# A fused decoder layer on one core: softmax maxima computed 13 steps ahead in place of 10, several loads and the row of maxima issued from ScalarE's DMA queue, and the query jobs moved inside a unit

## The chip, the core and the metric

The kernel runs on one core of one Trainium2 chip. The metric is the device time of one execution in microseconds (us). Before the change it is 1456.58 us, the median of three runs (1452.56 to 1457.45).

The engines named below: TensorE (PE; its weight loads are shown as PEld), VectorE (DVE), ScalarE (ACT), GpSimd (POOL) and SyncE (SP), which only issues DMAs. An engine works through its own list of instructions strictly in order and waits at semaphores.

## The reference

One post-norm decoder layer in float32 for a batch of 2 with 1024 tokens each of width 512: self-attention with 16 query heads of width 32 over 4 shared key/value heads, masked cross-attention with 16 heads onto 2048 context tokens each, and an expert stage in which every token goes through the one expert (of 8) that its router rates highest. After each part: add the input and layer-norm.

```python
attn = softmax(einsum('bghnd,bhsd->bghns', q, k) * 32 ** -0.5)
x = layernorm(x + einsum('bghns,bhsd->bghnd', attn, v) @ wo.T + bo)
scores = where(mask == 1, -1e9, einsum('bhqd,bhkd->bhqk', Q, K) / sqrt(32))
x = layernorm(x + (softmax(scores) @ V) @ Wo.T + bo)
probs = softmax(x @ router_w + router_b)
y = max(probs) * (x @ expert_w[argmax(probs)] + expert_b[argmax(probs)])
x = layernorm(x + y)
```

## The kernel before

**Steps and units.** The attention work is cut into 160 steps. The first 128 are self-attention: 16 units u of 8 steps, one unit for four query heads and 512 queries, one step c for 128 keys. The last 32 are cross-attention: 16 units of 2 steps. `begin(u)` is a unit's first step, `STEPS[n]` is the pair (u, c) of step n.

In a step TensorE makes four score tiles (`score_tile`, L965; in cross-attention L969 and L971), ScalarE turns each into probabilities with one exponential (`exps`, L826), and TensorE multiplies the step before with the values (`products`, L987). GpSimd adds the probabilities of two steps (`pair_sum`, L695), and every second step TensorE sums those over the keys (`sums`, L997). Three banks of PSUM hold score tiles, so TensorE can be at most three tiles ahead of ScalarE.

**The maxima.** A softmax needs the maximum of each query's scores before its first exponential. The kernel computes the scores a second time, transposed, on TensorE (`max_tile`, L946; in cross-attention L951 and L954) and reduces them on VectorE (`max_part`, L1226), four tiles a step, ahead of the unit that needs them: step s makes the group `group_at(s)` of tiles, and eight groups make a unit. When a unit's last group is done, the job `("T", u)`, one step later, transposes the maxima (L1043), ScalarE copies them to `m_row` (L790), and SP issues a DMA of 8 KB (`row_of_maxima`, L356) that lays them as row 96 beside the queries in `qst`. The score tile multiplies that row with a row of -1 in the keys, so the maximum is subtracted in the matmul itself. TensorE therefore waits, at the first step of every unit, for that DMA (`mrow`).

**Jobs.** Smaller pieces of work lie between the steps, in the table that `fillers()` writes: `FILL[n, w]` is what is done in step n, before (w = 0) or after (w = 1) the products. All use one PSUM bank, one after the other. A query job `("Q", v)` projects the queries of unit v, ScalarE and VectorE split them into a high and a low part (`high` L783, `low` L1243), SP stores the three parts to HBM (`store_head`, L327; 3 DMAs of 256 KB), and later loads them back in another layout into one of three slots of `qst` (`load_queries`, L344). `high` waits until the store of the head before last has landed, since there are two buffers. Other jobs are the output projections (`WO`, L1072), the transposes of the normed rows (`TR`, L1079), and keys and values of cross-attention (`CK`, `CV`).

**SP's list.** All DMAs of this part except eight fills of scratch memory (POOL, L666) are issued by SP, in the order of its program: at each step the loads due there, among them a 256 KB piece of the mask (`load_mask`, L363, which waits for ScalarE's sums over an earlier piece), at c = 2 and c = 4 the four short DMAs that turn a unit's sums into reciprocals (`den_sc`, `dcomp`, `rec_sc`, `bc`; L583 to L592, each waiting for the one before), then the row of maxima and the stores of the step's jobs. `bc` is what GpSimd's `scaled` (L689) multiplies the unit's result with.

**The front.** Before step 0 the list `FRONT` projects keys, values and the first three units' queries and makes the first ten groups of maxima. SP issues all loads of weights and of x, then the stores of the first heads; ScalarE's first `high` waits for the three bias loads, of which `bv` is the last in SP's list.

Of the kernel before, what the change touches and what calls it, by code (L numbers as in the profile page):

```python
# [5 lines left out]
F32 = mybir.dt.float32  # L6
# [10 lines left out]
P = 128  # L17
# [50 lines left out]
def slot(s):  # L68
# [11 lines left out]
         ("V", 2), ("g", 4), ("g", 5), ("K", 3), ("g", 6), ("g", 7), ("V", 3), ("T", 0), ("g", 8), ("g", 9)]  # L80
# [3 lines left out]
def fillers():  # L84
# [73 lines left out]
def decoder_layer(nc, x, xT, ctxT, mask, wqT, bq, wkT, bk, wvT, bv, woT, bo,  # L158
                  xwqT, xbq, xwkT, xbk, xwvT, xbv, xwoT, xbo, rw, rb, ew, eb, out):
    with ExitStack() as ctx:  # L160
# [145 lines left out]
        def _(sp):  # L306
# [3 lines left out]
            for dst, src in ((bq_s, bq), (bk_s, bk)):  # L310
                sp.dma_start(dst[:, :], src).then_inc(s["biasq"], 16)
            sp.dma_start(wq[:, :, 0:P], wqT[:, 0:P].rearrange("(k p) n -> p k n", p=P)).then_inc(s["w_q0"], 16)
            sp.dma_start(xt[1], xT_r[:, :, 512:1024]).then_inc(XTS[1], 16)
            sp.dma_start(wq[:, :, P:], wqT[:, P:].rearrange("(k p) n -> p k n", p=P)).then_inc(s["w_q1"], 16)
            sp.dma_start(wkv[:, :, P:], wvT.rearrange("(k p) n -> p k n", p=P)).then_inc(s["w_v"], 16)
            sp.dma_start(bv_s[:, :], bv.broadcast_to([P, P])).then_inc(s["biasq"], 16)
# [37 lines left out]
            def row_of_maxima(v):  # L354
                sp.wait_ge(s["mi_free"], JOB["T", v] + 1)
                sp.dma_start(qst[96:97, v % 3, :, :].rearrange("o h (i t) -> o (h i) t", t=P).bitcast(F32), m_row[:, :].bitcast(F32))\  # L356
                  .then_inc(s["mrow"], 16)

# [32 lines left out]
            for t in range(2, 4):  # L391
                sp.dma_start(xt[t], xT_r[:, :, t * 512:(t + 1) * 512]).then_inc(XTS[t], 16)
            sp.wait_ge(s["consts"], 21)
# [26 lines left out]
            row_of_maxima(0)  # L420
# [88 lines left out]
            for n in range(NSTEP):  # L509
# [48 lines left out]
                if n == BLOCK_STEP:  # L558
                    for r in range(16, 20):
                        load_residual(r)  # L560
                    sp.wait_ge(s["mi_mm"], JOB["WO", 3, 3] + 1)
                    load_expert(0)
                    sp.wait_ge(s["mi_mm"], JOB["Q", 31] + 1)
                    load_expert(1)
                if n == begin(24):
                    sp.wait_ge(s["sc"], 4 * begin(24))
                    load_expert(2)
                if n == begin(25):
                    sp.wait_ge(s["st0"], stored(len(HEADS) - 2))
                    sp.wait_ge(s["st1"], stored(len(HEADS) - 1))  # L570
                    load_expert(3)
# [7 lines left out]
                if u >= 1 and u - 1 <= 14 and n < NSELF + 8:  # L579
                    w = u - 1  # L580
                    if c == 2:
                        sp.wait_ge(s["lev"], w + 1)
                        sp.dma_start(den_sc[w, :].rearrange("(h t) -> h t", h=4), dn[0:P:DH, w % 2, :]).then_inc(s["dn_st"], 16)  # L583
                        sp.wait_ge(s["dn_st"], 16 * w + 16)
                        sp.dma_start(dcomp[:, :], den_sc[w, :].rearrange("(p t) -> p t", p=P)).then_inc(s["dc_ld"], 16)
                    if c == 4:
                        sp.wait_ge(s["rc"], w + 1)
                        sp.dma_start(rec_sc[w, :].rearrange("(p t) -> p t", p=P), rcomp[:, :]).then_inc(s["rc_st"], 16)
                        sp.wait_ge(s["rc_st"], 16 * w + 16)
# [41 lines left out]
        def _(pool):  # L631
# [87 lines left out]
            for n in range(NSTEP + 3):  # L719
# [18 lines left out]
                if 1 <= u <= 15 and c == 6:  # L738
                    scaled(u - 1)
# [28 lines left out]
        def _(act):  # L768
# [760 lines left out]
```

## Time and profile before

| | us |
|---|---|
| median of three runs | 1456.58 |
| the profiled execution | 1453.32 |
| span of its trace | 1451.2 |
| PE busy | 1157.4 (80%) |
| POOL busy | 606.7 (42%) |
| DVE busy | 628.0 (43%) |
| ACT busy | 559.1 (39%) |
| mean granted clock of PE | 0.894 of full speed |

The trace counts from its own start; the execution takes 2.1 us more than its span. The granted clock is 1.00 at 2.4 GHz and 0.5 at 1.2 GHz; means between the two say what part of a stretch was at which level. By time the trace divides into the front (to 117.8 us, where step 0 begins), self-attention (score tiles from 118.4 to 936.8 us), cross-attention (from 940.5 to 1260.0 us) and the expert stage (matmuls from 1353.1 us on).

### The profile page before, as it was taken

To read this page: it belongs to the slowest core of one execution; us is meant where nothing else is said; L and a number is where in the kernel's file an instruction comes from. 1 tells how busy PE (TensorE), PEld (TensorE's weight loads), DVE (VectorE), ACT (ScalarE), POOL (GpSimd) and SP (SyncE) were. 2 spreads that over 40 slices of the span, in tenths; PEclk is the share of its full clock that TensorE was granted. 3 is DMA by queue.
4 is the path that set the end of the run, shared out by engine and by line. 5 is a ranking of instruction groups with operands and counts; after the bars stand their busy time and mean duration, and the time that the engine had idled before them with its cause. 6 is when DMAs were issued, how large, how long until landed. Compare 5 with 4: busy or idle time off the path is not lost.

```text
span 1451.2 us, 15321 instructions
## 1 busy us (share of the span) xinstructions
PE 1157.4 (80%) x5000; PEld 553.7 (38%) x5000; DVE 628.0 (43%) x1092; ACT 559.1 (39%) x1161; POOL 606.7 (42%) x495
## 2 busy tenths in 40 slices
PE   5488888898886878895968997997859989772797
PEld 2344333333432333432344442443324545242343
DVE  0256544454433554433434542254434556332244
ACT  0005655574644534432323453543323444411111
POOL 3003444544533445532424864545234536455122
PEclk9688998999998989998989999999978999975899
DMA  8353333333423211232322323132236220104332
GB/s 340 125 168 118 95 97 96 98 104 87 121 95 120 77 42 54 66 102 90 98 75 86 108 69 107 36 86 72 82 92 186 80 73 24 59 0 175 112 114 67
DMA packets 85666, 141.48 MB, mean 97 GB/s; under 512 B 12146, under 2 KB 28146, under 8 KB 85578
## 3 DMA queue, kind: packets, MB, share of 16 engines
q1 hardware_dynamic: 81036, 125.65, 28.5%
q0 software_dynamic: 4544, 14.77, 2.6%
q8 instruction: 44, 0.72, 0.2%
q14 instruction: 42, 0.34, 0.1%
HBM read 89.43 MB, written 51.74 MB: 97 GB/s over the span
## 4 chain that ended last, share of the span: by engine, by line
PE 52%; DMA 22%; DVE 7%; SPq 6%; issue 5%; ACT 4%; POOL 4%; POOLq 0%; DVEq 0%; ACTq 0%
DMA qst<-m_row 11%; PE ps L946 8%; PE ps L1072 8%; PE ps L987 7%; PE ps L965 6%; PE ps L1040 5%; PE ps L1200 5%; PE ps L997 3%; SPq L327 3%; DMA k_sc<-area 2%; DMA rec_sc<-rcomp 2%; DVE m_part L1226 2%; PE ps L951 2%; DMA qst<-q_sc 2%; POOL area L695 2%
## 5 line engine op out<-in xcount | busy, mean ns | idle before, releaser
L695 POOL TENSOR_TENSOR area<-area 128x512 f32<-128x512 f32 x320 | 397.5, 1274 | 511.6 <-PE ps L987 504.5
L826 ACT ACTIVATE area<-ps 128x512 f32<-128x512 f32 x640 | 342.5, 600 | 324.6 <-PE ps L965 243.3
L1226 DVE TENSOR_REDUCE m_part<-ps 128x1 f32<-128x512 f32 x512 | 332.4, 685 | 223.5 <-PE ps L946 223.0
L946 PE MATMUL ps<-kst,qst 96*128 96x512 f32 x512 | 261.7, 515 | 134.6 <-DMA qst<-m_row 90.1
L946 PEld LDWEIGHTS ps<-kst,qst 96*128 96x128 f32 x512 | 105.5, 207 | 314.1 <-DVE m_part L1226 138.4
L965 PE MATMUL ps<-qst,kst 97*128 97x512 f32 x512 | 200.6, 437 | 20.2 <-ACT area L826 11.5
L987 PE MATMUL ps<-area,vall 128*32 128x512 f32 x1280 | 183.0, 646 | 0.0
L965 PEld LDWEIGHTS ps<-qst,kst 97*128 97x128 f32 x512 | 106.8, 210 | 50.9 <-ACT area L826 19.0
L1228 DVE TENSOR_REDUCE m_part<-ps 128x2 f32<-128x512 f32 x128 | 85.9, 681 | 77.7 <-PE ps L954 77.6
L951 PE MATMUL ps<-kst,qst 96*128 96x256 f32 x256 | 75.2, 377 | 38.9 <-DMA qst<-m_row 15.0
L689 POOL TENSOR_TENSOR atta<-atta,dn 128x512 f32<-128x512 f32 x17 | 21.7, 1274 | 179.4 <-DVE dn L1296 179.4
L997 PE MATMUL ps<-area,ones 128*32 128x512 f32 x640 | 88.5, 626 | 0.0
L1040 PE MATMUL ps<-xty,area 128*128 128x512 f32 x160 | 77.5, 630 | 9.4 <-POOL two_ones L663 8.5
L969 PE MATMUL ps<-qst,kst 97*128 97x512 f32 x128 | 75.7, 623 | 5.3 <-ACT area L826 5.3
L951 PEld LDWEIGHTS ps<-kst,qst 96*128 96x128 f32 x256 | 49.2, 204 | 63.6 <-DMA qst<-m_row 20.7
L1200 PE MATMUL ps<-area,atta 128*128 x160 | 72.8, 598 | 0.1
L1072 PE MATMUL ps<-atta 128*128 128x512 f32 x128 | 64.5, 654 | 8.9 <-POOL atta L689 6.8
L852 ACT ACTIVATE pc<-area,minus 128x256 bf16<-128x256 int32 x128 | 64.4, 517 | 0.0
L1040 PE MATMUL ps<-xty,atta 128*128 128x512 f32 x128 | 59.9, 611 | 4.6 <-DVE area L1243 4.6
L1072 PE MATMUL ps<-area,atta 128*128 128x512 f32 x128 | 61.8, 628 | 0.5 <-ACT m_row L790 0.4
L1296 DVE RECIPROCAL dn<-dn 128x128 f32<-128x128 f32 x68 | 59.0, 913 | 0.0
L763 POOL DMA_INDIRECT out_dram<-vall,atta x20 | 19.7, 985 | 81.5 <-DVE vall L1483 81.5
(153 smaller groups left out, 1090.9 us busy)
## 6 DMA issues: line engine op xcount, KB each, us to landing
q_sc<-area SPq DMA_DIRECT2D x96, 256.0 KB
qst<-q_sc SPq DMA_DIRECT2D x32, 768.0 KB, 5.9
area<-mask_dram SPq DMA_DIRECT2D x64, 256.0 KB, 3.0
area<-ew_dram SPq DMA_DIRECT2D x8, 1024.0 KB, 8.9
xs_sc<-pc POOLq DMA_DIRECT2D x8, 774.0 KB, 15.5
atta<-xs_sc SPq DMA_DIRECT2D x20, 258.0 KB, 2.7
xty<-xT_dram SPq DMA_DIRECT2D x4, 1024.0 KB, 15.3
xres<-x_dram SPq DMA_DIRECT2D x16, 256.0 KB, 3.9
```

The lines of the kernel that those rows point to most:

```text
L695: nc.gpsimd.tensor_tensor(probs[slot(2 * q)][:, h, :], probs[slot(2 * q)][:, h, :], probs[1][:, h, :], ALU.add).then_inc(s["dadd"], 1)
L826: nc.scalar.activation(probs[slot(n)][:, h, :], ps[:, (4 * n + h) % 3, :], ACT.Exp, scale=SCALE).then_inc(s["exp"], 1)
L946: last = mm(ps[:, bank, :], qst[0:R, u % 3, h, i * P:(i + 1) * P], kst[0:R, k * S + half * 512:k * S + half * 512 + 512], start=True, stop ...
L951: mm(ps[:, bank, i * GK:(i + 1) * GK], qst[0:R, u % 3, h, (2 * f + i) * P:(2 * f + i + 1) * P], kst[0:R, k * S + h * GK:k * S + (h + 1) * ...
L965: mm(ps[:, bank, :], kst[0:R + 1, k * S + c * P:k * S + (c + 1) * P], qst[0:R + 1, u % 3, h, :], start=True, stop=True)\
L987: last = mm(ps[h * DH:(h + 1) * DH, BANK_O, :], v, probs[slot(n)][:, h, :], start=(c == 0), stop=(c == chunks(u) - 1), skip_group_check=True)
L997: last = mm(ps[h * DH:(h + 1) * DH, BANK_L, :], ones[:, 0:DH], probs[slot(2 * q)][:, h, :], start=(c == 0), stop=(c == chunks(u) - 2), ski ...
L1040: last = mm(ps[:, bank, :], w[:, k, c0:c0 + P], xt[t][:, k, :], start=(k == 0), stop=(k == KC - 1))
L1072: last = mm(ps[:, bank, :], att[:, (u0 + k) % 8, i * P:(i + 1) * P], (wo if kind == "WO" else wq)[:, k, :], start=(k == 0), stop=(k == KC ...
L1200: mm(ps[:, n % 4, :], xsT[:, n % 2, k, :], area[:, ds(expert * (KC * D) + k * D, D)], start=(k == 0), stop=True, skip_group_check=True)
L1226: nc.vector.reduce_max(m_part[:, n // 2, n % 2:n % 2 + 1], ps[:, bank, :], AX.X).then_inc(s["a_red"], 1)
L1228: nc.vector.reduce_max(m_part[:, 2 * n:2 * n + 2, 0], ps[:, bank, :].rearrange("p (i k) -> p i k", i=2), AX.X).then_inc(s["a_red"], 1)
```

## The change

It has four parts. The line numbers of the kernel after shift by up to 14.

1. Maxima are made 13 steps ahead in place of 10: `FRONT` has three more groups, and self-attention's steps 115 to 117 make none.
2. Jobs move. `("T", u)` follows the maxima and comes at the fourth step (c = 3) of the unit before in place of its seventh. The query job of unit v moves from c = 5 to c = 0 of unit v - 3. `WO`, `TR` and the query jobs of cross-attention move one step later. The four DMAs of the reciprocals are issued at c = 2, 3, 5 and 6 in place of 2, 2, 4 and 4; VectorE's reciprocal moves to c = 4 and GpSimd's `scaled` to c = 7.
3. ScalarE issues DMAs. It issues the row of maxima right behind its own copy of it (waiting for that copy to end), half of the first loads (two biases, x tile 1, the value weights, `bv`, the rest of the query weights), x tiles 2 and 3 behind its fourth `high`, and the weights of experts 0 to 3.
4. The wait for GpSimd's constants moves from the head of the lists to where one is first read.

```diff
 def group_at(s):
-    if s <= 117:
-        return s + 10
+    if s <= 114:
+        return s + 13
...
-         ("V", 2), ("g", 4), ("g", 5), ("K", 3), ("g", 6), ("g", 7), ("V", 3), ("T", 0), ("g", 8), ("g", 9)]
+         ("V", 2), ("g", 4), ("g", 5), ("K", 3), ("g", 6), ("g", 7), ("V", 3), ("T", 0), ("g", 8), ("g", 9), ("g", 10), ("g", 11), ("g", 12)]
...
     for v in range(3, 16):
-        put(v - 3, 5, 1, ("Q", v))
+        put(v - 3, 0, 1, ("Q", v))
     for t in range(3):
         for i in range(4):
-            put(4 * t + 5, i, 0, ("WO", t, i))
-            put(4 * t + 5, 4 + i, 0, ("TR", t, i))
+            put(4 * t + 5, 1 + i, 0, ("WO", t, i))
+            at[begin(4 * t + 5) + 5 + i, 0].append(("TR", t, i))
         for i in range(4):
-            put(4 * t + 6, 1 + i, 0, ("Q", 16 + 4 * t + i))
+            put(4 * t + 6, 2 + i, 0, ("Q", 16 + 4 * t + i))
...
@block.sync
-            row_of_maxima(0)
...
-                    if c == 4:
+                    if c == 5:
                         sp.wait_ge(s["rc"], w + 1)
...
-                        if job[0] == "T":
-                            row_of_maxima(job[1])
...
@block.scalar
+            def row_of_maxima(v):
+                act.wait_ge(s["mi_free"], JOB["T", v] + 1)
+                if v >= 3:
+                    act.wait_ge(s["sc"], 4 * begin(v - 2))
+                act.dma_start(qst[96:97, v % 3, :, :].rearrange("o h (i t) -> o (h i) t", t=P).bitcast(F32), m_row[:, :].bitcast(F32))\
+                   .then_inc(s["mrow"], 16)
...
                     nc.scalar.activation(m_row[:, :], ps[0:16, BANK_M, 0:P], ACT.Copy).then_inc(s["mi_free"], 1)
+                    row_of_maxima(job[1])
...
+            act.dma_start(xt[1], xT_r[:, :, 512:1024]).then_inc(XTS[1], 16)
+            act.dma_start(wkv[:, :, P:], wvT.rearrange("(k p) n -> p k n", p=P)).then_inc(s["w_v"], 16)
+            act.dma_start(bv_s[:, :], bv.broadcast_to([P, P])).then_inc(s["biasq"], 16)
+            act.dma_start(wq[:, :, P:], wqT[:, P:].rearrange("(k p) n -> p k n", p=P)).then_inc(s["w_q1"], 16)
             act.wait_ge(s["biasq"], 16 * 3)
-            act.wait_ge(s["consts"], 21)
             for job in FIRST:
                 if job[0] in ("K", "Q"):
                     high(job)
+                if job == ("Q", 1):
+                    for t in range(2, 4):
+                        act.dma_start(xt[t], xT_r[:, :, t * 512:(t + 1) * 512]).then_inc(XTS[t], 16)
+            act.wait_ge(s["consts"], 21)
+            row_of_maxima(0)
...
+                if n == BLOCK_STEP:
+                    act.wait_ge(s["mi_mm"], JOB["WO", 3, 3] + 1)
+                    load_expert(0)
...
+                if n == begin(24) + 1:
+                    load_expert(2)
```

How the instructions stand, first TensorE's list at the end of the front (maxima L946, then L956; the transpose of unit 0's maxima L1043, then L1053; the first score tile L965, then L975), before:

```order
L946 MATMUL ps<-kst,qst 128x512 x8
L1036 MATMUL ps<-area,xty 128x128 x16
L1043 MATMUL ps<-ident,m_fin 16x128
L946 MATMUL ps<-kst,qst 128x512 x9
L965 MATMUL ps<-qst,kst 128x512
```

and now:

```order
L956 MATMUL ps<-kst,qst 128x512 x8
L1046 MATMUL ps<-area,xty 128x128 x16
L1053 MATMUL ps<-ident,m_fin 16x128
L956 MATMUL ps<-kst,qst 128x512 x21
L975 MATMUL ps<-qst,kst 128x512
```

Twelve more tiles of maxima stand between the transpose of unit 0's maxima and the first score tile.

Second, SP's list over the first steps of self-attention's unit 1 and the last of unit 0, before, with the semaphores waited for (`qst<-m_row` is the row of maxima, `q_sc<-area` the store of a query job, `qst<-q_sc` the load of a unit's queries):

```order
L327 DMA q_sc<-area 4x32x512 [waits mi_free]
L327 DMA q_sc<-area 4x32x512 x2
L363 DMA area<-mask_dram 128x512 [waits m_scan]
L356 DMA qst<-m_row 1x16x128 [waits mi_free]
L363 DMA area<-mask_dram 128x512 [waits m_scan]
L344 DMA qst<-q_sc 96x4x512 [waits sc,st1]
L363 DMA area<-mask_dram 128x512 [waits m_scan] x3
L583 DMA den_sc<-dn 4x512 [waits lev]
L585 DMA dcomp<-den_sc 128x16 [waits dn_st]
```

and now:

```order
L352 DMA area<-mask_dram 128x512 [waits m_scan] x7
L338 DMA qst<-q_sc 96x4x512 [waits sc,st1]
L352 DMA area<-mask_dram 128x512 [waits m_scan]
L321 DMA q_sc<-area 4x32x512 [waits mi_free]
L321 DMA q_sc<-area 4x32x512 x2
L352 DMA area<-mask_dram 128x512 [waits m_scan] x2
L557 DMA den_sc<-dn 4x512 [waits lev]
L352 DMA area<-mask_dram 128x512 [waits m_scan]
L560 DMA dcomp<-den_sc 128x16 [waits dn_st]
```

The row of maxima has left SP's list, and the store of the next queries stands behind the load of queries in place of ahead of it.

Third, ScalarE's list around the copy of unit 2's maxima (exponentials L826, then L808; sums over the mask L852, then L834), before:

```order
L852 ACTIVATE pc,grp<-area,minus 128x256 [waits m_scan]
L790 ACTIVATE m_row<-ps 16x128 [waits mrow,mi_mm]
L826 ACTIVATE area<-ps 128x512 [waits pv,dadd,sc]
L826 ACTIVATE area<-ps 128x512 [waits dadd,sc] x3
L852 ACTIVATE pc,grp<-area,minus 128x256 [waits m_scan,mi_in3]
```

and now:

```order
L834 ACTIVATE pc,grp<-area,minus 128x256 [waits m_scan]
L771 ACTIVATE m_row<-ps 16x128 [waits mrow,mi_mm]
L763 DMA qst<-m_row 1x16x128 [waits mi_free]
L808 ACTIVATE area<-ps 128x512 [waits den,sc]
L808 ACTIVATE area<-ps 128x512 [waits sc] x3
```

The DMA of the row stands between the copy and the next step's exponentials.

## Rows read from the trace of the kernel before

**Rows 1.** The page's chain that ended last, by engine and line
```profile
DMA qst<-m_row 11%; PE ps L946 8%; PE ps L1072 8%; PE ps L987 7%; PE ps L965 6%; PE ps L1040 5%; PE ps L1200 5%; PE ps L997 3%; SPq L327 3%; DMA k_sc<-area 2%; DMA rec_sc<-rcomp 2%; DVE m_part L1226 2%; PE ps L951 2%; DMA qst<-q_sc 2%; POOL area L695 2%
```
**Rows 2.** Waits of engines: for what, us in total, times, longest
```profile
PE ps L946 <- DMA qst<-m_row: 90.1, 14, 14.4
...
ACT area L783 <- DMA q_sc<-area: 30.0, 5, 7.0
...
POOL atta L689 <- DMA bc<-rec_sc: 18.5, 4, 9.7
...
PE ps L951 <- DMA qst<-m_row: 15.0, 7, 9.0
...
PE ps L965 <- DMA qst<-m_row: 8.5, 1, 8.5
```
**Rows 3.** Timeline at one unit's end: start us, us, engine, line, what, [idle before]
```profile
231.65 1.75 SPq L327 DMA_DIRECT2D q_sc<-area  x3
...
235.05 0.79 SPq L356 DMA_DIRECT2D qst<-m_row  x1
...
243.76 0.35 SPq L344 DMA_DIRECT2D qst<-q_sc  x1
244.61 0.79 PE L946 MATMUL ps<-kst,qst 96*128 96x512 f32 x1 [5.97 <-DMA qst<-m_row]
```
**Rows 4.** Timeline, TensorE alone: products of some steps, and a boundary
```profile
260.52 1.07 PE L987 MATMUL ps<-area,vall 128*32 128x512 f32 x8
...
267.98 1.06 PE L987 MATMUL ps<-area,vall 128*32 128x512 f32 x8
...
276.84 1.07 PE L987 MATMUL ps<-area,vall 128*32 128x512 f32 x8
280.15 1.06 PE L987 MATMUL ps<-area,vall 128*32 128x512 f32 x8
...
287.49 0.79 PE L946 MATMUL ps<-kst,qst 96*128 96x512 f32 x1 [5.42 <-DMA qst<-m_row]
...
295.34 1.07 PE L987 MATMUL ps<-area,vall 128*32 128x512 f32 x8
```
**Rows 5.** Two stretches: length, busy PE PEld DVE ACT POOL, clock, DMA, GB/s
```profile
342.00:380.00 38.00, 35.43 (x149) 15.63 (x148) 19.93 (x37) 24.36 (x53) 24.39 (x17) 1.00 0.23 71
211.00:254.00 43.00, 36.03 (x173) 16.60 (x169) 21.83 (x35) 25.91 (x66) 20.93 (x17) 0.88 0.31 93
```
**Rows 6.** Chain of waits in the front: start us, us, what
```profile
6.06 17.09 DMA bv_s<-bv_dram
...
26.73 16.38 DMA k_sc<-area
...
45.84 12.65 DMA k_sc<-area
```
**Rows 7.** Timeline of the front's end, VectorE and TensorE
```profile
108.72 3.84 DVE L1226 TENSOR_REDUCE m_part<-ps 128x1 f32<-128x512 f32 x6
...
117.80 0.79 PE L946 MATMUL ps<-kst,qst 96*128 96x512 f32 x1 [4.39 <-DMA qst<-m_row]
```
**Rows 8.** Timeline, TensorE alone: two products, two steps without maxima apart
```profile
918.36 1.06 PE L987 MATMUL ps<-area,vall 128*32 128x512 f32 x8
...
924.91 1.07 PE L987 MATMUL ps<-area,vall 128*32 128x512 f32 x8
```
**Rows 9.** Two rows of maxima in cross-attention, chain of waits
```profile
1056.76 10.43 DMA qst<-m_row
...
1131.81 1.78 DMA qst<-m_row
```
**Rows 10.** Issue on SP, ns min/median/max: loads (with landing) and stores of queries
```profile
L344 SPq DMA_DIRECT2D qst<-q_sc x32: 318/356/2337, 59.0 to 1209.4; - x32
...
DMA to landing us min/median/max: 5.2/5.9/13.2
...
L327 SPq DMA_DIRECT2D q_sc<-area x96: 536/560/4441, 32.2 to 1051.9; - x96
```

More of the change, by code:

```diff
@@ L309, in _ @@
             sp.dma_start(xt[0], xT_r[:, :, 0:512]).then_inc(XTS[0], 16)
-            for dst, src in ((bq_s, bq), (bk_s, bk)):
-                sp.dma_start(dst[:, :], src).then_inc(s["biasq"], 16)
             sp.dma_start(wq[:, :, 0:P], wqT[:, 0:P].rearrange("(k p) n -> p k n", p=P)).then_inc(s["w_q0"], 16)
[L313 to L316, printed above, removed]
             def store_head(job):
@@ L389, in load_expert @@
                              ew[e * D:(e + 1) * D, :].rearrange("(k p) n -> p k n", p=P)).then_inc(s[f"f_w{e}"], 16)
-            for t in range(2, 4):
-                sp.dma_start(xt[t], xT_r[:, :, t * 512:(t + 1) * 512]).then_inc(XTS[t], 16)
-            sp.wait_ge(s["consts"], 21)
             store_head(("K", 0))
@@ L560, in _ @@
                         load_residual(r)
[L561 to L571, printed above, removed]
                 for t in range(1, 3):
@@ L583, in _ @@
                         sp.dma_start(den_sc[w, :].rearrange("(h t) -> h t", h=4), dn[0:P:DH, w % 2, :]).then_inc(s["dn_st"], 16)
+                    if c == 3:
                         sp.wait_ge(s["dn_st"], 16 * w + 16)
                         sp.dma_start(dcomp[:, :], den_sc[w, :].rearrange("(p t) -> p t", p=P)).then_inc(s["dc_ld"], 16)
-                    if c == 4:
+                    if c == 5:
                         sp.wait_ge(s["rc"], w + 1)
                         sp.dma_start(rec_sc[w, :].rearrange("(p t) -> p t", p=P), rcomp[:, :]).then_inc(s["rc_st"], 16)
+                    if c == 6:
                         sp.wait_ge(s["rc_st"], 16 * w + 16)
@@ L737, in _ @@
                         mask_part(4 * b + n - n0)
-                if 1 <= u <= 15 and c == 6:
+                if 1 <= u <= 15 and c == 7:
                     scaled(u - 1)
@@ L872, in general, with load_expert @@
                                         nc.scalar.activation(d_p[:, h, :], ps[:, BANK_M, :], ACT.Exp, scale=SCALE).then_inc(chain, 1)
+                        act.wait_ge(chain, D_ALL + 1)
+                        act.sem_inc(s["passed"], 1)
+            def load_expert(e):
+                act.dma_start(area[:, e * KC * D:(e + 1) * KC * D].rearrange("p (k n) -> p k n", k=KC),
+                              ew[e * D:(e + 1) * D, :].rearrange("(k p) n -> p k n", p=P)).then_inc(s[f"f_w{e}"], 16)
+            xT_r = xT.rearrange("(k p) t -> p k t", p=P)
+            for dst, src in ((bq_s, bq), (bk_s, bk)):
+                act.dma_start(dst[:, :], src).then_inc(s["biasq"], 16)
+            act.dma_start(xt[1], xT_r[:, :, 512:1024]).then_inc(XTS[1], 16)
+            act.dma_start(wkv[:, :, P:], wvT.rearrange("(k p) n -> p k n", p=P)).then_inc(s["w_v"], 16)
+            act.dma_start(bv_s[:, :], bv.broadcast_to([P, P])).then_inc(s["biasq"], 16)
+            act.dma_start(wq[:, :, P:], wqT[:, P:].rearrange("(k p) n -> p k n", p=P)).then_inc(s["w_q1"], 16)
             act.wait_ge(s["biasq"], 16 * 3)
-            act.wait_ge(s["consts"], 21)
             for job in FIRST:
@@ L884, in _ @@
                     general()
+                if n == BLOCK_STEP:
+                    act.wait_ge(s["mi_mm"], JOB["WO", 3, 3] + 1)
+                    load_expert(0)
+                    act.wait_ge(s["mi_mm"], JOB["Q", 31] + 1)
+                    load_expert(1)
+                if n == begin(24) + 1:
+                    load_expert(2)
+                if n == begin(25):
+                    act.wait_ge(s["st0"], stored(len(HEADS) - 2))
+                    act.wait_ge(s["st1"], stored(len(HEADS) - 1))
+                    load_expert(3)
                 if n < NSTEP:
@@ L1135, in general @@
                         pe.sem_inc(s["passed"], 1)
-            pe.wait_ge(s["consts"], 21)
             for job in FRONT:
+                if job[0] == "T":
+                    pe.wait_ge(s["consts"], 21)
                 if job[0] == "g":
@@ L1399, in _ @@
                             logits(job)
-                if 1 <= u <= 15 and c == 3:
+                if 1 <= u <= 15 and c == 4:
                     dve.wait_ge(s["dc_ld"], 16 * u)
```

4 lines of the change are left out of this document (removed).

## The prediction

> **What bounds the kernel now.** I read the chain that ended last first: its largest entry is no engine but a transfer of 8 KB, the row of maxima, with 11% of the span [rows 1]. The list of waits says where: TensorE waited for that row 14 times at the first maxima of a unit, 90.1 us in all, and once at a first score tile, 8.5 us [rows 2]. That is 98.6 us, of which 4.39 is in front of step 0 [rows 7] and 94.2 stands at 14 boundaries of self-attention; unit 14 alone has none.
>
> The timeline of one boundary shows why. SP issues the three stores of a query job at 231.65, the row of maxima at 235.05, and TensorE goes on at 244.61 [rows 3]: the row, 8 KB, needs 9.5 us, and ends 0.9 us after the stores ahead of it on SP's queue (SP's next load, which waits for them, starts at 243.76). The job that makes the maxima comes two steps before they are used, and two steps are 7.46 us (260.52 to 267.98) [rows 4]. So a late start and a queue meet.
>
> A boundary costs more than its wait. From 280.15 to 295.34 two steps take 15.19 us in place of 7.46: 7.73 for a wait of 5.42, 2.3 more [rows 4]. The first maxima tile behind the wait takes 0.79 us. The stretch with a boundary has a granted clock of 0.88, one without has 1.00 at 35.43 of 38 us busy [rows 5]: after the idle time TensorE is at 1.2 GHz for some us. Twelve of the 14 boundaries wait 4.5 us or more and start again slowly; the other two wait under 2 us and do not.
>
> **The change part by part**, against the profiled execution: 1453.3 us, a span of 1451.2 and 2.1 around it. The median of the runs is 3.3 above it.
>
> *The boundaries.* The transposing job now comes five steps before the unit, 2.5 pairs of 7.46 or 18.7 us, against the 9.5 that the row needed at the back of SP's queue, which it leaves besides. The wait goes wherever the row takes under 18 us. -94.2. The slow restarts go with it: 12 x 2.3 = -27.6. What is late next is the load of queries: maxima of unit u + 2 now start at the fourth step of unit u, not the seventh; SP issues the load when unit u - 1 has its last scores. That leaves three steps, one with a query job: 8.86 (267.98 to 276.84) and 7.46 [rows 4], 16.3 us, against a median of 5.9 to land and 13.2 at the longest [rows 10]. The load no longer waits for its store, which moves from three to eight steps ahead of it. So nothing comes back in a unit with one query job.
>
> *Units 6, 10 and 14* have four query jobs of cross-attention beside their own. In the front the stores of two heads land one behind the other between 43.1 and 58.5 us [rows 6], 7.7 us a head, so five keep SP's queue busy for 38 us, and with masks and loads between them it is nearly as long as TensorE's work of the unit: 30 us of steps and five jobs of 4.7 (8.86 less the 4.15 of a step without one), some 53 us. The short DMAs of the reciprocals lie in that queue, and GpSimd waits for `bc`; before, it did so 4 times, 9.7 us at most [rows 2]. Now `scaled` stands at c = 7, ahead of that step's pair of sums, which the next exponentials need. Bounds: 0 if the extra step between these DMAs covers it, 3 x 14.4 = 43 us if these units lose again the longest boundary wait there was [rows 2]. I take 3 us each, +9: GpSimd's 9.7 less the slack of nearly a pair of steps.
>
> *ScalarE's issues.* In self-attention 15 times it waits for its own copy and issues the row. SP's issue of the row at the boundary above took 0.79 us [rows 3]. In a stretch with a boundary ScalarE is busy 25.9 of 43 us [rows 5], so in a unit of some 34.5 us there are 8 free. Behind the issue stand the next step's exponentials, and behind those the score tiles. Bounds 0 and 15 x 0.8 = 12; I take +4, a third, since three banks lie between.
>
> *Steps 115 to 117* lose their maxima, which go to the front. A pair of steps without maxima took 6.55 us (918.36 to 924.91) [rows 8], 0.9 less: -1.4 for three steps. In the front 12 tiles come one behind the other, and VectorE's reductions pace them: 3.84 us for six [rows 7], so +7.7. These tiles lie behind unit 0's transpose and hide its row: -4.4 for the wait and -2.3 for its slow restart.
>
> *The first loads.* The chain there is `bv`, which lands 17.1 us after its issue, then twice a store of keys of 16.4 and 12.7 us [rows 6]. `bv` moves to a shorter list, and the first store loses 2 MB of x tiles ahead of it on its queue. But these 2 MB now lie beside the second store of keys, which is on the same chain, and fills of scratch memory by POOL lie beside everything. From both sides: -12 (half of `bv`'s 17.1, since 1.3 of 3.6 MB remain ahead of it, and the 3.7 by which the first store is longer than the second), and +4 (`bv` no sooner, and the second store now the one with the 2 MB). I take -5, near the middle, for want of a row with two queues at once.
>
> *Cross-attention.* The row at 1056.76 took 10.43 us, others there 1.78 [rows 9]; its wait of 9.0 is the longest of 15.0 us [rows 2]. On ScalarE's queue it has no stores ahead: -8 and -2.3 for the restart. The loads of experts 0 to 2, 1 MB each, move to that same queue, and expert 2's now is issued in the same step as a row, not a step ahead: +2. Together -8. The rest of cross-attention and the expert stage keep their order.
>
> *What the Trainium skill makes of the second queue.* DMA: Bandwidth & Descriptors, section Issuing engines are not separate DMA queues, says that DMAs from any engine run on the same 16 DMA engines and interleave, so that issuing from several saves only issue time. By it the first loads and cross-attention gain nothing. The same page, section Queues, rings and completion order, has each DMA engine take turns between the queues that have work, by which a row on its own queue passes stores that wait on SP's; no row here has two such queues at once. The first rule alone is the first rival below.
>
> The sum: -94.2 - 27.6 + 9 + 4 - 1.4 + 7.7 - 4.4 - 2.3 - 5 - 8 = -122.2. Span 1329.0, execution 1331.1, and 3.3 more for a median: **1334 us**.
>
> **The rivals.**
>
> *Shared engines.* A second queue buys nothing: a row takes as long as the stores in flight, and the first loads land when they did. The boundaries still go, since 9.5 us fit into 18.7; -5 and -8 fall away: 1347. For it speaks that in the front all transfers together moved much the same data either way; against it that 8 KB need 1.78 us where no store is ahead [rows 9].
>
> *The queue keeps the heavy units.* Behind units 6, 10, 11 and 14, whose stores fill SP's queue, the wait returns in another form: late loads of queries, ScalarE held at a store that has not landed (5 times, 30.0 us, already now [rows 2]), GpSimd at `bc`. Four waits of up to 14.4 us, with 2.3 each for the restart, less the 9 already counted: at most 58, and with the mean of the longest and of ScalarE's 6.0 (10.2 us) 41. 1375.
>
> *The edit does not do what it says.* The load of queries becomes in every unit what the row was, since it is due three steps sooner. The 94.2 and 27.6 come back, the 9 does not: 1447. It decides if a load lands later than 16.3 us behind the unit's start; against it stands 13.2 at the longest.
>
> *Slower.* ScalarE is held in its issues of rows. SP's issue of a store took up to 4.44 us when its queue was full [rows 10]. At 4.44 for each of 31 rows, with nothing hidden, ScalarE loses 138 us, its exponentials with it, 4 of which I counted: 1468. It decides from 3.9 us a row exposed on (122 / 31). Against it: 0.79 us for the row itself, on a queue that will hold little else.
>
> **How the numbers follow.** Forecast 0.52, with a range of its own of 1310 to 1360 from the bounds of the front, the heavy units and ScalarE; shared engines 0.14; heavy units 0.18; the load of queries 0.07; ScalarE held 0.05; better than all terms (heavy units at 0, the front at -12) near 1300, 0.04. A range of 1303 to 1390 leaves out the load of queries, ScalarE held, a part of the heavy units and of the best case, some 0.18. About 0.3% (4.4 us) is what a measurement of this kernel tells from no change. Faster: all but ScalarE held and half of the load of queries, 0.92; same 0.03, slower 0.05.
>
> **What the profile after would show.** Right: no entry of the row of maxima among TensorE's waits in self-attention, units 1 to 4 of some 34.6 us (four pairs and one query job) in place of 43, a granted clock of 0.97 or more from the first step to cross-attention, the first score tile near 114 us (117.8 - 5 - 6.7 + 7.7). Wrong: TensorE waiting for queries at a unit's fourth step; ScalarE idle before `high` for a store in units 6, 10 and 14 above 6 us each, or GpSimd before `scaled`; issue times of some us on ScalarE. If the restarts stay although the waits are short, the 27.6 is wrong; if the first score tile comes behind 118 us, the front is.

## The result, and the profile after

| | before | after |
|---|---|---|
| median of 4 runs | 1454.99 us | 1395.13 us (1393.12 to 1399.77) |
| ratio, 95% interval | | 0.959 (0.957 to 0.961) |
| span of the trace | 1451.2 us | 1391.0 us |

The change is worth 60 us, half of the 122 forecast. Cut by the trace at three places, the first score tile of step 0, the products of the last step but one of self-attention (937.9 before, 845.1 after) and the end, the stretches read:

| stretch | before | after | difference | predicted |
|---|---|---|---|---|
| front, to the first score tile | 118.4 | 123.8 | +5.4 | -4.0 |
| self-attention | 819.5 | 721.3 | -98.2 | -110.2 |
| cross-attention and expert stage | 513.3 | 545.9 | +32.6 | -8.0 |

So most of the forecast's gain came where it was looked for, and two thirds of the error lie in cross-attention, which became slower.

The page's chain that ended last, of the kernel after, answers to [rows 1]: the row of maxima has fallen from 11% to 3% of the span.

```profile
PE ps L956 9%; PE ps L997 9%; PE ps L1082 8%; PE ps L1050 7%; PE ps L975 6%; PE ps L1211 5%; PE ps L1007 4%; DMA qst<-m_row 3%; PE ps L961 3%; DMA k_sc<-area 2%; POOL area L669 2%; DVE m_part L1237 2%; PE ps L979 2%; DMA qst<-q_sc 2%; PE ps L964 2%
```

The list of waits of the kernel after (for what, us in total, times, longest) answers to [rows 2]:

```profile
POOL atta L663 <- DMA bc<-rec_sc: 56.8, 9, 14.7
...
PE ps L961 <- DMA qst<-m_row: 23.9, 8, 4.9
ACT area L757 <- DMA q_sc<-area: 23.3, 5, 7.0
```

TensorE no longer waits for the row at the maxima of self-attention (L956 now; 90.1 us before) nor at a score tile (8.5). In cross-attention (L961 now) the wait has grown from 15.0 to 23.9 us. GpSimd's wait for `bc` has tripled, from 18.5 to 56.8.

A window of the kernel after, about one unit of self-attention (length, busy PE PEld DVE ACT POOL, clock, DMA, GB/s), answers to [rows 5]:

```profile
205.00:240.00 35.00, 34.02 (x177) 14.97 (x173) 22.05 (x36) 26.54 (x71) 21.18 (x17) 1.00 0.39 115
```

All of self-attention and cross-attention, of the kernel after:

```profile
123.00:845.00 722.00, 659.70 (x3063) 295.99 (x3064) 359.02 (x609) 395.42 (x880) 384.09 (x300) 0.96 0.33 101
845.00:1203.00 358.00, 284.73 (x1261) 139.47 (x1280) 159.81 (x261) 128.09 (x216) 143.77 (x108) 0.89 0.27 79
```

The same two stretches of the kernel before:

```profile
118.00:938.00 820.00, 683.64 (x3080) 314.61 (x3084) 366.97 (x617) 397.95 (x880) 383.52 (x300) 0.91 0.29 89
938.00:1265.00 327.00, 270.81 (x1277) 131.66 (x1277) 159.03 (x260) 127.41 (x216) 143.36 (x108) 0.94 0.30 86
```

Most slow restarts of self-attention are gone: the granted clock rose from 0.91 to 0.96 and the same work keeps TensorE busy 24 us less. In cross-attention it went the other way: 0.94 to 0.89, and 14 us more busy for the same work.

**Where cross-attention lost.** The timeline of the last boundary ahead of it, before (SP's and ScalarE's queues, the copy, and TensorE's next maxima):

```profile
938.00 0.27 ACT L790 ACTIVATE m_row<-ps 16x128 fp32r<-16x128 f32 x1
938.29 0.56 SPq L356 DMA_DIRECT2D qst<-m_row  x1
938.95 0.52 SPq L344 DMA_DIRECT2D qst<-q_sc  x1
939.51 0.48 SPq L351 DMA_DIRECT2D kst<-xk_sc  x1
...
940.15 0.51 PE L951 MATMUL ps<-kst,qst 96*128 96x256 f32 x2 [0.33 <-DMA qst<-m_row]
```

and after:

```profile
844.69 0.33 SPq L338 DMA_DIRECT2D qst<-q_sc  x1
845.06 0.48 SPq L345 DMA_DIRECT2D kst<-xk_sc  x1
845.23 0.27 ACT L771 ACTIVATE m_row<-ps 16x128 fp32r<-16x128 f32 x1
845.53 0.53 ACTq L763 DMA_DIRECT2D qst<-m_row  x1
...
851.91 0.79 PE L961 MATMUL ps<-kst,qst 96*128 96x256 f32 x2 [4.86 <-DMA qst<-m_row]
```

Before, SP stood at the wait for the copy and so issued the 8 KB of the row first and the 1.1 MB of queries (768 KB) and keys (384 KB) behind it: 1.9 us from issue to TensorE. After, nothing holds SP: queries and keys go out 0.8 and 0.5 us ahead of the row, and the row, on a queue of its own, takes 6.4 us. The first maxima behind the wait need 0.79 us in place of 0.51.

The front of the kernel after, from the chain of waits (start us, us, what), which answers to [rows 6]:

```profile
1.33 9.49 DMA xty<-xT_dram
...
21.09 17.13 DMA k_sc<-area
...
40.94 16.45 DMA k_sc<-area
...
64.81 0.81 PE ps L956
```

and its end, TensorE's timeline, which answers to [rows 7]:

```profile
113.92 10.03 PE L956 MATMUL ps<-kst,qst 96*128 96x512 f32 x13 [0.17 <-DVE m_part L1237]
123.75 0.63 PE L975 MATMUL ps<-qst,kst 97*128 97x512 f32 x1
```

`bv` is off the chain, but the first maxima come at 64.81 against 65.32 before. The last 13 tiles of maxima take 10.03 / 13 = 0.77 us each, where 0.64 was forecast. Two windows (columns as in [rows 5]), the tiles just ahead of them and these 13, and one row of VectorE beside the 13:

```profile
110.08:113.92 3.84, 3.00 (x6) 1.11 (x6) 3.84 (x7) 0.63 (x1) 0.00 (x0) 1.00 0.26 97
113.92:123.75 9.83, 9.12 (x13) 3.85 (x14) 8.51 (x13) 0.00 (x0) 0.00 (x0) 0.53 0.00 1
...
116.95 1.36 DVE L1237 TENSOR_REDUCE m_part<-ps 128x1 f32<-128x512 f32 x2 [0.22 <-PE ps L956]
```

In the first window VectorE is busy throughout and sets the pace, at 0.64 us a tile; in the second TensorE runs near 1.2 GHz, and it is VectorE that waits, 0.22 us after every second tile.

### The profile page after: what moved, and what is told of

Its sections match the earlier page's. It is cut to its first block, busy times and chain, and to the rows that moved or that the text cites. A ratio compares the mean times of both kernels' runs of the same rounds, so it can differ in the third digit from the quotient of the medians.

```text
span 1391.0 us, 15326 instructions
## 1 busy us (share of the span) xinstructions
PE 1156.1 (83%) x4977; PEld 545.4 (39%) x5000; DVE 627.1 (45%) x1092; ACT 557.4 (40%) x1161; POOL 606.8 (44%) x495
## 4 chain that ended last, share of the span: by engine, by line
PE 62%; DMA 13%; DVE 7%; issue 5%; POOL 5%; ACT 4%; SPq 2%; POOLq 0%; ACTq 0%; DVEq 0%
PE ps L956 9%; PE ps L997 9%; PE ps L1082 8%; PE ps L1050 7%; PE ps L975 6%; PE ps L1211 5%; PE ps L1007 4%; DMA qst<-m_row 3%; PE ps L961 3%; DMA k_sc<-area 2%; POOL area L669 2%; DVE m_part L1237 2%; PE ps L979 2%; DMA qst<-q_sc 2%; PE ps L964 2%
## 5 line engine op out<-in xcount | busy, mean ns | idle before, releaser
L808 ACT ACTIVATE area<-ps 128x512 f32<-128x512 f32 x640 | 340.6, 600 | 288.6 <-PE ps L975 157.5
L956 PE MATMUL ps<-kst,qst 96*128 96x512 f32 x512 | 254.1, 501 | 47.2 <-DVE m_part L1237 31.7
L975 PE MATMUL ps<-qst,kst 97*128 97x512 f32 x512 | 188.3, 411 | 25.9 <-ACT area L808 25.8
L956 PEld LDWEIGHTS ps<-kst,qst 96*128 96x128 f32 x512 | 99.4, 195 | 226.5 <-DVE m_part L1237 137.2
L997 PE MATMUL ps<-area,vall 128*32 128x512 f32 x1280 | 177.8, 629 | 0.2 <-issue 0.2
L1239 DVE TENSOR_REDUCE m_part<-ps 128x2 f32<-128x512 f32 x128 | 86.3, 683 | 110.2 <-PE ps L964 70.7
L961 PE MATMUL ps<-kst,qst 96*128 96x256 f32 x256 | 82.1, 407 | 56.9 <-DMA qst<-m_row 23.9
L975 PEld LDWEIGHTS ps<-qst,kst 97*128 97x128 f32 x512 | 98.1, 193 | 57.5 <-ACT area L808 35.6
L1050 PE MATMUL ps<-xty,area 128*128 128x512 f32 x160 | 77.4, 629 | 14.7 <-DMA xty<-xT_dram 11.0
L979 PE MATMUL ps<-qst,kst 97*128 97x512 f32 x128 | 83.2, 682 | 5.3 <-ACT area L808 5.3
L961 PEld LDWEIGHTS ps<-kst,qst 96*128 96x128 f32 x256 | 54.4, 224 | 83.2 <-DMA qst<-m_row 29.7
L834 ACT ACTIVATE pc<-area,minus 128x256 bf16<-128x256 int32 x128 | 64.7, 522 | 1.2 <-DMA area<-mask_dram 1.2
```

Of the source, the lines that this page charges most:

```text
L808: nc.scalar.activation(probs[slot(n)][:, h, :], ps[:, (4 * n + h) % 3, :], ACT.Exp, scale=SCALE).then_inc(s["exp"], 1)
L956: last = mm(ps[:, bank, :], qst[0:R, u % 3, h, i * P:(i + 1) * P], kst[0:R, k * S + half * 512:k * S + half * 512 + 512], start=True, stop ...
L961: mm(ps[:, bank, i * GK:(i + 1) * GK], qst[0:R, u % 3, h, (2 * f + i) * P:(2 * f + i + 1) * P], kst[0:R, k * S + h * GK:k * S + (h + 1) * ...
L975: mm(ps[:, bank, :], kst[0:R + 1, k * S + c * P:k * S + (c + 1) * P], qst[0:R + 1, u % 3, h, :], start=True, stop=True)\
L979: mm(ps[:, bank, :], kst[0:R + 1, col:col + P], qst[0:R + 1, u % 3, h, :], start=True, stop=True)
L997: last = mm(ps[h * DH:(h + 1) * DH, BANK_O, :], v, probs[slot(n)][:, h, :], start=(c == 0), stop=(c == chunks(u) - 1), skip_group_check=True)
```

## The experiments

The theory: of the missing 62 us, 40 are cross-attention's, where SP no longer issues the row ahead of its loads; the rest is the front and the units of self-attention with many jobs. The rivals: ScalarE's queue itself is slow, or the experts' loads on it do the harm. Each variant ran four times, beside the kernel before, whose median was 1452.7 to 1453.5 us. Times by stretch below are read at the products of steps, as above.

**SP held in cross-attention until the row has landed.**

```diff
                 for w in range(2):
                     for job in FILL[n, w]:
+                        if job[0] == "T" and job[1] >= 16:
+                            sp.wait_ge(s["mrow"], 16 * job[1] + 16)
                         if job[0] in ("Q", "CK"):
```

> Edit: in cross-attention alone SP again stands still until a unit's row of maxima has landed, before it goes on to the next loads of queries, keys and residuals; the row is still issued by ScalarE. Theory (the 30 us that cross-attention lost come from loads that SP now issues ahead of the row, on DMA engines that both queues share): rows of units 16 to 31 land in 2 to 3 us instead of 5 to 6.7, and the time falls from 1395 to 1362 to 1372. Rival 1 (rows on ScalarE's queue are slow whatever else is in flight): no gain, 1395 to 1405, since SP waits longer still. Rival 2 (the loads of experts on ScalarE's queue do the harm): under 8 us of gain, 1387 to 1395.

Measured: 1367.7 us, ratio 0.941 (0.939 to 0.944). The same boundary in its timeline:

```profile
849.42 0.53 ACTq L765 DMA_DIRECT2D qst<-m_row  x1
851.23 0.33 SPq L338 DMA_DIRECT2D qst<-q_sc  x1
...
851.26 0.50 PE L963 MATMUL ps<-kst,qst 96*128 96x256 f32 x2 [0.31 <-DMA qst<-m_row]
```

The row takes 1.8 us on ScalarE's queue too, with next to nothing beside it (the DMA engines are busy for 0.02 of the time from 849.4 to 851.2, against 0.79 while the changed kernel's row is under way). The queue is not slow; the loads issued ahead of the row were the cause.

**Rows of cross-attention issued by SP again** (self-attention's stay with ScalarE).

```diff
                     nc.scalar.activation(m_row[:, :], ps[0:16, BANK_M, 0:P], ACT.Copy).then_inc(s["mi_free"], 1)
-                    row_of_maxima(job[1])
+                    if job[1] < 16:
+                        row_of_maxima(job[1])
...
+                        if job[0] == "T" and job[1] >= 16:
+                            row_of_maxima(job[1])
```

> Edit: rows of maxima of units 16 to 31 are issued by SP again, as in the kernel before; the rows of self-attention stay with ScalarE, 13 steps ahead. Theory (lost order between row and loads): as with SP held until the row has landed, 1360 to 1370. Rival 1 (ScalarE's queue is slow for rows): 1360 to 1370 too, but then the run with SP held stays at 1395 or above. Rival 2 (the loads of experts on ScalarE's queue): under 8 us of gain, 1387 to 1395.

Measured: 1363.1 us, 0.938 (0.936 to 0.940). From the last products but one of self-attention to the last but one of cross-attention it takes 328.9 us, nearly as before the change (327.5), against 357.9. This one edit is worth 32 us.

**Experts' loads on SP again**, at the places they had before.

```diff
-                if n == BLOCK_STEP:
-                    act.wait_ge(s["mi_mm"], JOB["WO", 3, 3] + 1)
-                    load_expert(0)
...
+                    sp.wait_ge(s["mi_mm"], JOB["WO", 3, 3] + 1)
+                    load_expert(0)
```

> Edit: the loads of experts 0 to 3 go back to SP and to the places they had before; all rows stay on ScalarE's queue. Theory (lost order between row and loads): within 5 us of the changed kernel, 1390 to 1400. Rival 2 (experts' loads on ScalarE's queue cost cross-attention its 30 us): 1365 to 1375.

Measured: 1394.2 us, 0.960 (0.957 to 0.962), the changed kernel's time. That rival falls.

**First loads on SP again.**

```diff
-            act.dma_start(xt[1], xT_r[:, :, 512:1024]).then_inc(XTS[1], 16)
+            sp.dma_start(xt[1], xT_r[:, :, 512:1024]).then_inc(XTS[1], 16)
...
-                        act.dma_start(xt[t], xT_r[:, :, t * 512:(t + 1) * 512]).then_inc(XTS[t], 16)
+                sp.dma_start(xt[t], xT_r[:, :, t * 512:(t + 1) * 512]).then_inc(XTS[t], 16)
```

> Edit: the first loads (biases, x tiles 1 to 3, weights of values and of the other queries) go back to SP's queue, in the order they had before; nothing else. Theory (all queues share the DMA engines, so a second queue at the start only changes which load lands first): first tile of maxima within 1 us of 64.8, 1392 to 1398. Rival, as the prediction had it (the second queue saves 5 us there): 1400, with the first tile of maxima near 70. Third way (the second queue harms the front): 1385 to 1391.

Measured: 1387.8 us, 0.953 (0.947 to 0.958). Its chain in front of the first maxima at 64.07:

```profile
6.72 15.25 DMA bv_s<-bv_dram
...
24.86 17.35 DMA k_sc<-area
...
44.94 12.63 DMA k_sc<-area
```

What the second queue won on `bv` it lost again: the first x tile lands later (7.53 to 10.96 us), and the second store of keys grows from 12.6 to 16.5 us beside the x tiles. The first maxima come where the theory had them, but the time fell in the third range, in which the second queue does harm. Little of that lies in the front: of the 5.9 us between the two profiled executions, 2.2 are gone by the products of step 0. The same edit, made on two other kernels further down, gained 5.0 and 1.1 us. So the second queue of the first loads gains nothing; how much it costs is open.

**Ten steps ahead again**, all else as in the change.

```diff
-    if s <= 114:
-        return s + 13
+    if s <= 117:
+        return s + 10
...
-         ("V", 2), ("g", 4), ("g", 5), ("K", 3), ("g", 6), ("g", 7), ("V", 3), ("T", 0), ("g", 8), ("g", 9), ("g", 10), ("g", 11), ("g", 12)]
+         ("V", 2), ("g", 4), ("g", 5), ("K", 3), ("g", 6), ("g", 7), ("V", 3), ("T", 0), ("g", 8), ("g", 9)]
```

> Edit: the changed kernel with maxima 10 steps ahead again and 10 units of maxima in front of step 0; rows on ScalarE's queue, first loads and query jobs as in the change. Theory (late start is the main cause; the row shares the DMA engines with the stores and loads in flight, as in cross-attention, and lands in 5 to 7 us): about half of the 14 waits at boundaries return with 1 to 4 us and a slow start behind some, the front gives back 8 to 11, 1395 to 1420. Rival (the queue alone was the cause; a row on its own queue lands in about 2 us): no waits at boundaries, 1383 to 1388, better than the changed kernel.

Measured: 1377.3 us, 0.946 (0.940 to 0.952): 18 us faster than the change with 13, and faster even than the rival's 1383 to 1388; its mechanism, no waits at the boundaries, is what the trace shows. TensorE's waits for the row at the maxima of self-attention:

```profile
PE ps L956 <- DMA qst<-m_row: 1.2, 2, 0.7
```

and the end of its front:

```profile
112.45 0.80 PE L956 MATMUL ps<-kst,qst 96*128 96x512 f32 x1 [0.51 <-DMA qst<-m_row]
113.04 0.63 PE L975 MATMUL ps<-qst,kst 97*128 97x512 f32 x1
```

With the row on ScalarE's queue and the query jobs moved, ten steps are enough: 1.2 us of waits at the maxima of self-attention, 0.51 in front of step 0. The first score tile comes at 113.0 in place of 123.8, and self-attention gains about 5 us more (703.4 against 708.9 from the products of step 0 to those of the last step but one).

**Thirteen ahead, but all rows issued by SP** (only the first, in the front, by ScalarE).

```diff
-                    row_of_maxima(job[1])
+                    if job[1] < 1:
+                        row_of_maxima(job[1])
...
+                        if job[0] == "T":
+                            row_of_maxima(job[1])
```

> Edit: maxima 13 steps ahead as in the change, but all rows of maxima but the first issued by SP, as before the change. Theory (18.7 us ahead of use hide even the 9.5 us of a row at the back of SP's queue): units 1 to 4 stay at 34.6 us, cross-attention is as in the kernel before, 1358 to 1372; units 6, 10 and 14 may lose a few us. Rival (the queue matters as much as the late start): waits for the row return at most boundaries of self-attention, units 1 to 4 at 38 to 43 us, 1400 to 1450.

Measured: 1365.8 us, 0.937 (0.933 to 0.942). Units 1 to 4 take 34.6, 34.7, 34.6 and 38.1 us, as in the changed kernel (the last ends in the first jobs of unit 5). In self-attention TensorE waits for no row here either. But it is not the 9.5 us row that the early start hides: with the query jobs moved, the 31 rows that SP issues take 1.8 us in the median. What the early start does without the moved jobs, and the moved jobs without the early start, no run shows.

**The kernel before, with one edit: rows of units 1 to 15 issued by ScalarE.**

```diff
-                        if job[0] == "T":
+                        if job[0] == "T" and job[1] >= 16:
                             row_of_maxima(job[1])
...
                     nc.scalar.activation(m_row[:, :], ps[0:16, BANK_M, 0:P], ACT.Copy).then_inc(s["mi_free"], 1)
+                    if job[1] < 16:
+                        row_of_maxima(job[1])
```

> Edit: the kernel before with one thing changed: the rows of maxima of units 1 to 15 are issued by ScalarE behind its copy; 10 steps ahead, everything else as before. Theory (ScalarE's queue alone takes away the waits of self-attention, since the row no longer stands behind the stores of a query job on SP's queue): units 1 to 3 at 34.6 to 36 us, no change in front of step 0 or in cross-attention, 1340 to 1360. Rival (the query jobs had to leave the seventh step as well; their stores share the DMA engines with the row): waits of 1 to 4 us at most boundaries, 1365 to 1410.

Measured: 1366.2 us, 0.941 (0.937 to 0.945), at the lower edge of the rival's range. Units 1 to 3 take 35.2 to 35.8 us, as the theory had them, but short waits remain, as the rival had it. TensorE's waits in it, for the row alone:

```profile
PE ps L960 <- DMA qst<-m_row: 11.4, 7, 7.5
PE ps L955 <- DMA qst<-m_row: 9.2, 9, 4.2
```

The boundary, where SP has issued the stores of a query job (the last two of three) ahead of the row:

```profile
254.47 1.14 SPq L327 DMA_DIRECT2D q_sc<-area  x2
...
257.03 0.53 ACTq L789 DMA_DIRECT2D qst<-m_row  x1
...
261.36 0.50 PE L955 MATMUL ps<-kst,qst 96*128 96x512 f32 x1 [0.44 <-DMA qst<-m_row]
...
265.26 0.34 SPq L344 DMA_DIRECT2D qst<-q_sc  x1
```

The row needs 4.3 us here against 9.5 at the back of SP's queue [rows 3], and lands while the stores are still under way (SP's load that waits for them starts at 265.26). This edit alone removes 81 of the 90 us and gains 87, more than the whole change. What lies between it and the changed kernel with 10 ahead and the rows of cross-attention on SP (1346, below) is the moved jobs and DMAs, at 20 us; they were not split further.

**Ten ahead and cross rows on SP together; then the first loads on SP as well.** Both are put together from the edits shown.

> Edit: the changed kernel with 10 steps ahead (1377 by itself) and with the rows of units 16 to 31 on SP (1363 by itself). Theory (the two costs, in front of step 0 and in cross-attention, are apart and add up): 1377 - 32 = 1345, 1338 to 1350. Rival (they overlap in some later wait): 1355 or more.

Measured: 1346.3 us, 0.928 (0.923 to 0.932).

> Edit: as the run with 10 ahead and cross rows on SP, and the first loads on SP's queue again. By the run that had only the first loads on SP (7 us faster than the changed kernel, of which 2.2 in front of step 0): 1337 to 1345. If that gain was chance: as the run before it.

Measured: 1345.2 us, 0.926 (0.922 to 0.929). The two costs add up; the queue of the first loads moves 1.1 us here, less than the runs of either scatter.

**GpSimd's fills of scratch memory late**, on the 1363 us kernel, first loads on ScalarE's and then on SP's queue.

```diff
-            for j in range(8):
+            def fill(j):
                 pool.dma_start(xs_sc[j * ZT * P:(j + 1) * ZT * P, :].rearrange("(n p) d -> p n d", p=P),
...
                     for h in range(4):
                         pair_sum(n // 2, h)
+                    if 24 <= n < 40:
+                        fill((n - 24) // 2)
```

> Edit: rows of units 16 to 31 issued by SP again (the run that took 1363), and GpSimd's eight fills of scratch memory, 6.3 MB, moved from the start of the kernel into units 3 and 4, one every second step. Theory (in front of step 0 all queues share the DMA engines, and the fills make the two stores of keys on the path long): the stores fall from 17.1 and 16.5 us to 8 to 10, the first tile of maxima from 64.8 to 48 to 56, the time to 1346 to 1357. Rival (the stores take 16 us by themselves, whatever else moves): first tile of maxima above 62, 1360 to 1368.

> Edit: as the run with late fills, and the first loads on SP's queue in the order of the kernel before. Theory (without the fills the first loads find the engines free on either queue, and the x tiles stand ahead of the first store on SP's but not beside the second): within 4 us of the run with late fills and first loads on ScalarE's queue, 1342 to 1358. Rival, as the prediction had it (a second queue saves 5 us there): 5 us or more above that run.

Measured: 1365.6 us, 0.941 (0.935 to 0.947), and 1360.6, 0.935 (0.931 to 0.940): no gain clear of noise over the 1363, and both outside what the theory gave. In the front the first store of keys fell to 10.2 us and the first maxima came at 55.02, as expected; the second store stayed at 16.4. The chain of the first of the two runs:

```profile
18.82 10.16 DMA k_sc<-area
...
31.72 16.42 DMA k_sc<-area
...
55.02 0.81 PE ps L966
```

The first maxima come 10 us sooner, but the fills then lie beside the short DMAs of a reciprocal, and VectorE stands in front of the maxima (timeline, unit 4):

```profile
277.18 0.77 POOL L647 DMA_DIRECT2D xs_sc<-pc  x1
281.04 0.33 SPq L565 DMA_DIRECT2D dcomp<-den_sc  x1
283.86 0.25 DVE L1425 RECIPROCAL rcomp<-dcomp 128x16 f32<-128x16 f32 x1 [7.92 <-DMA dcomp<-den_sc]
...
284.71 0.79 PE L966 MATMUL ps<-kst,qst 96*128 96x512 f32 x1 [7.12 <-DVE m_part L1247]
```

In the 1363 us kernel the reciprocals of units 2 to 4 waited 0.28 to 0.74 us. Unit 4 takes 47.5 us in place of 38.2 and gives 9.3 of the 10 back.

**Fills at the last step of units 0 to 7**, on the 1345 us kernel.

```diff
+                    if u < 8 and c == 7:
+                        fill(u)
```

> Edit: as the run with 10 ahead, cross rows and first loads on SP, and the eight fills of scratch memory moved behind the start, one at the last step of each of units 0 to 7, where no short DMA of the reciprocals is under way. Theory (the late fills saved 10 to 12 us in front of step 0, and gave 9.3 us back in unit 4, where VectorE waited 7.9 us for a reciprocal's row beside a fill): now the saving stays, 1328 to 1337. Rival (the fills cost about the same wherever they lie): 1337 to 1347.

Measured: 1330.8 us (1329.8 to 1332.5), 0.916 (0.912 to 0.920), the fastest of all: 64 us under the changed kernel. The products of step 0 come at 112.7 in place of 124.7, and of the units 0 to 8 none is longer by more than 0.4 us than in the 1345 us kernel. The saving stays, so the rival falls. In its chain the stores of keys take 11.0 and 14.6 us, against 20.2 and 12.7 there:

```profile
17.68 10.96 DMA k_sc<-area
31.35 14.62 DMA k_sc<-area
```

## Why the prediction was wrong

Put in a row, the medians take the change apart, in this one order: before 1453; rows of self-attention on ScalarE 1366; everything but the next two added 1346; 13 ahead in place of 10 added 1363; cross rows on ScalarE added 1395. Two of its parts cost 17 and 32 us, and the forecast had one of them as a gain and the other as a draw.

*The step that failed: cross-attention.* "On ScalarE's queue it has no stores ahead: -8 and -2.3 for the restart." The row had been slow once [rows 9], behind stores, and the step looked at that one. It did not ask what SP's own wait for the copy did for the other fifteen rows: it kept the next loads, 0.8 to 1.1 MB, behind the row. -8 became +32.6, 40.6 of the 62 us that are missing. Shown by giving SP a wait back (-27) and by giving the rows back (-32). Of the 30.4 that lie ahead of the last products but one, 8.9 are longer waits for the row, 14 a slower clock (busy time 270.8 to 284.7; with the rows on SP again 270.6), and 6.4 of the rest are at the jump over the general code (step 142), where TensorE now waits 14.93 in place of 8.57. That last wait is 11.6 with the rows on SP again; what it hangs on besides is open.

*The boundaries and their restarts (-94.2, -27.6): right.* Units 1 to 3 take 34.6 to 34.7 us as forecast, and the clock in such a unit is 1.00 (over all of self-attention 0.96, where 0.97 or more was to be seen). The reason given, "So a late start and a queue meet", holds for the queue: taking the row off it removes nearly all of the wait, with the late start as it was. What was missed is that this remedy would do alone and comes almost free, while the earlier start does not.

*Thirteen ahead in the front (+7.7 and -1.4, paid by the row's -4.4 and -2.3): a draw on paper, 17 to 18 us in the runs.* The forecast's own sign came, a first score tile behind 118 us. The last 13 tiles take 0.77 us, not 0.64: VectorE was to pace them, but behind 113.9 us, after eight tiles paced by VectorE, the granted clock falls from 1.00 to a mean of 0.53, and from there TensorE is the slower of the two. So step 0 starts slowly all the same (its first score tile takes 0.63 us, before and after), and the -2.3 is not to be seen. The row's wait of 4.4 would have fallen to 0.5 by the queue alone. Of the 17 to 18 us, 12.7 lie ahead of the products of step 0; the 5 in self-attention are not explained.

*The first loads (-5): -0.5 to the first maxima.* The runs with either queue show no gain of the second one. Within it, the bound that speaks of the second store of keys "with the 2 MB" beside it was what happened: 12.65 to 16.45. So in front of step 0 the first rival, shared engines, was right. The Trainium skill, DMA: Bandwidth & Descriptors, section Issuing engines are not separate DMA queues, says that DMAs of all issuing engines interleave on the same 16 DMA engines and that a second issuer saves only issue time. The first half agrees with the stores of keys and with the row of 6.4 us in cross-attention. The second half does not hold for a small transfer behind large ones: the row that took 9.5 us in SP's queue takes 4.3 in its own with the stores still in flight.

*The heavy units (+9) and ScalarE's issues (+4).* TensorE's waits of self-attention have no entry of the row any more, yet self-attention gained 98 us in place of 110. ScalarE's issues of the row took 0.5 to 0.6 us each (510/526/617 ns, least, median and most), and units 1 to 3 kept their forecast length with them; the slower rival falls. In the heavy units the mechanism was right, and the sign that was to speak against the forecast, GpSimd standing before `scaled`, came with 13.7, 14.7 and 8.5 us in units 6, 10 and 14. The trace shows how it reaches TensorE, here in unit 6:

```profile
416.46 1.26 POOL L663 TENSOR_TENSOR atta<-atta,bc 128x512 f32<-128x512 f32 x1 [13.69 <-DMA bc<-rec_sc]
...
419.03 0.60 ACT L808 ACTIVATE area<-ps 128x512 f32<-128x512 f32 x1 [5.45 <-POOL area L669]
419.68 0.79 PE L975 MATMUL ps<-qst,kst 97*128 97x512 f32 x1 [4.16 <-ACT area L808]
```

TensorE lost 4.16 us so in unit 6, 1.1 in unit 10 and 5.07 in unit 14, about the 9 that were counted. Units 5, 9 and 13 did not shrink (53.7, 54.0 and 48.3 us against 53.1, 53.9 and 47.0), but had only 1.4, 1.9 and 0 us of waits for the row to lose. The largest shortfall is in unit 11, with the projections of cross-attention's keys: its boundary had a wait of 11.75 us, 14.0 with the restart, and the unit became shorter by 4.7 (65.3 to 60.6). TensorE now waits 10.2 us there for VectorE, against 3.0 before, and half of that stands behind one short DMA of the reciprocals, under way beside stores of those keys:

```profile
643.09 1.28 SPq L560 DMA_DIRECT2D dcomp<-den_sc  x1
...
644.41 6.33 SPq L327 DMA_DIRECT2D xk_sc<-area  x6
649.19 0.25 DVE L1415 RECIPROCAL rcomp<-dcomp 128x16 f32<-128x16 f32 x1 [5.90 <-DMA dcomp<-den_sc]
...
650.05 0.80 PE L956 MATMUL ps<-kst,qst 96*128 96x512 f32 x1 [5.13 <-DVE m_part L1237]
```

Before the change VectorE waited 1.09 us at that place. This is read from the trace; no run took the wait away. The second rival, which had 41 us in units 6, 10, 11 and 14, named the right place, for about a third of its size: TensorE's longest waits in units 6, 11 and 14 come to 14.4.

## What to carry to other kernels

A wait that costs nothing may be holding something back. Before a DMA moves to another engine's queue, list what the old engine will now issue sooner, and whether that shares the DMA engines with the transfer that is waited for.

When two remedies cure the same wait, price each alone: the second one only brings its cost. Here one edit alone was worth more than the whole change.

## What the runs showed of the hardware that was not expected

The same 8 KB take 1.8 us with next to nothing else in flight, 4.3 us on a queue of their own beside a head's stores, 6.4 us on a queue of their own behind 1.1 MB of loads just issued on another, and 9.5 us at the back of a queue of stores. In these rows a second queue helps against what stands in the first queue, and less against what is already in flight.

The eight fills (6.3 MB) are on no list of TensorE's waits, and where they lie is worth 14 us: beside the first store of keys they make it 17 to 20 us in place of 10 to 11, and beside the load of a reciprocal they made VectorE wait 7.9 us.
